# Decoder layer with routed experts: the experts' tile table spread over partitions, all expert weights loaded without waits, 71 tiles, and another split of the last stage

**Profiler page.** How to read it: one execution, slowest core, us unless ns; L and a number is a source line. 1 busy time by engine, 2 the same in 40 slices (tenths; PEclk the granted TensorE clock), 3 DMA queues, 4 the chain that set the end, 5 groups by cost and what they waited for, 6 DMA issues and landing times.

```text
span 718.0 us, 21100 instructions
## 1 busy us (share of the span) xinstructions
PE 633.0 (88%) x6511; PEld 545.1 (76%) x6558; DVE 454.9 (63%) x1619; ACT 378.8 (53%) x971; POOL 285.4 (40%) x453
## 2 busy tenths in 40 slices
PE   4999999999679999999999986699999999999920
PEld 4999999998458777777777775478888888888810
DVE  3557777776646787787877775844444544444445
ACT  2355555555245565565565654655554555554516
POOL 8157666765100223332223434213333434333433
PEclk9999999999699999999999999999999999999975
DMA  7999991001786465665555522811111111111155
GB/s 212 211 197 202 197 198 36 0 0 32 169 201 134 129 155 140 158 162 143 130 152 140 139 58 75 243 42 44 41 44 44 44 44 44 44 44 44 31 173 193
DMA packets 117835, 80.56 MB, mean 112 GB/s; under 512 B 43292, under 2 KB 106660, under 8 KB 117796
## 3 DMA queue, kind: packets, MB, share of 16 engines
q1 hardware_dynamic: 111204, 68.71, 42.8%
q0 software_dynamic: 4352, 8.99, 4.1%
q10 hardware_dynamic: 2240, 2.36, 0.9%
HBM read 40.06 MB, written 37.57 MB: 108 GB/s over the span
## 4 chain that ended last, share of the span: by engine, by line
PE 70%; DMA 8%; SPq 6%; DVE 6%; ACT 4%; issue 4%; ACTq 0%; POOL 0%; DVEq 0%; POOLq 0%
PE bank L1005 14%; PE bank L1021 9%; PE bank L750 6%; PE bank L1012 5%; PE bank L731 3%; PE bank L835 3%; PE bank L871 2%; PE bank L855 2%; SPq L449 2%; DMA stack<-scr 2%; PE bank L858 2%; PE bank L875 2%; DMA scr<-qk_part 2%; PE bank L776 2%; ACT f_o L1267 2%
## 5 line engine op out<-in xcount | busy, mean ns | idle before, releaser
L1443 DVE TENSOR_REDUCE mx<-bank 128x4 f32<-128x512 f32 x128 | 86.5, 686 | 46.8 <-PE bank L835 45.6
L1005 PE MATMUL bank<-w_all,xeh 128*128 x288 | 108.9, 419 | 0.0
L333 POOL TENSOR_TENSOR spare_pool<-minus_half 1x1 f32<-1x1 f32 x88 | 16.2, 184 | 231.1 <-DVE y_out L1613 116.6
L1163 ACT ACTIVATE pT<-bank 128x512 f32<-128x512 f32 x128 | 72.5, 592 | 43.3 <-PE bank L858 41.8
L654 POOL DMA_INDIRECT parts<-y_out,part_i x72 | 70.8, 983 | 31.8 <-issue 30.4
L1021 PE MATMUL bank<-w_all,hT 128*128 x576 | 76.3, 276 | 1.0 <-DVE y_out L1613 1.0
L1021 PEld LDWEIGHTS bank<-w_all,hT 128*128 128x128 f32 x576 | 70.0, 192 | 1.4 <-issue 1.4
L634 POOL DMA_INDIRECT slots<-row,slot_i x64 | 62.7, 979 | 19.5 <-issue 19.2
L1606 DVE TENSOR_TENSOR hid<-sg,bank 128x512 f32<-128x512 f32 x72 | 49.5, 687 | 29.5 <-ACT sg L1254 26.6
L1259 ACT ACTIVATE hT<-bank 128x512 f32<-128x512 f32 x72 | 43.0, 597 | 40.9 <-PE bank L1012 40.9
L1005 PEld LDWEIGHTS bank<-w_all,xeh 128*128 128x128 f32 x288 | 54.8, 190 | 11.0 <-issue 0.4
(11 more groups left out here) (252 smaller groups left out, 1700.6 us busy)
## 6 DMA issues: line engine op xcount, KB each, us to landing
stack<-scr SPq DMA_DIRECT2D x192, 96.0 KB
slots<-pad_rows SPq DMA_DIRECT2D x8, 2145.0 KB, 29.0
xs_in<-slots SPq DMA_DIRECT2D x72, 65.0 KB, 1.8
y_in<-parts SPq DMA_DIRECT2D x16, 256.0 KB, 5.6
scr<-qk_part SPq DMA_DIRECT2D x16, 192.0 KB, 2.3
scr<-qk_part SPq DMA_DIRECT2D x32, 96.0 KB, 2.4
x_nat<-in_x_dram SPq DMA_DIRECT2D x8, 256.0 KB, 5.6
a_in<-x_nat SPq DMA_DIRECT2D x16, 128.0 KB, 3.1
```

The costliest lines, as they stand in the source:

```text
L1005: last = pe.matmul(b[:, :], xx[q][:, :], mine[:, w + part, :], start=(z_ == 0), stop=(z_ == 2))
L1163: nc.scalar.activation(pT[j][:, g, :], bank[4 + g % 2][:, :], ACT.Exp, scale=HD ** -0.5).then_inc(p_r, 1)
L1443: nc.vector.tensor_reduce(mx[j][:, HG * g:HG * g + HG], bank[2 + g % 2][:, :].rearrange("p (h k) -> p h k", h=HG), AX_X, ALU.max).then_inc ...
```

**Timings so far.**

- median of three runs: 723.72 us (717.2 to 724.6)
- the profiled execution: 719.82 us, span 718.0 us
- TensorE busy: 633.0 us, 88%
- VectorE busy: 454.9 us, 63%
- ScalarE busy: 378.8 us, 53%
- GpSimd busy: 285.4 us, 40%
- first gate matmul of the tile loop: at 467.7 us
- last scatter issued: at 688.1 us

**Reference program.**

```python
router_logits = x @ router_w.T
routing_weights = softmax(router_logits)
top_k_weights, top_k_index = top_k(routing_weights, 2)
...
def expert_step(acc, ew):
    gw, uw, dw, w = ew            # [512,128], [512,128], [128,512], [tokens]
    hid = silu(x @ gw.T) * (x @ uw.T)
    return acc + w[:, None] * (hid @ dw.T)
...
x = layernorm(x + ffn(x))
```

**Modification.**

- The table is computed with one tile per partition; the running sum over the experts takes three additions of shifted rows. TensorE then turns the two columns (row and weight column) into rows on one partition, and one copy takes them to SBUF. The chain has 14 steps and stands behind the routing and expert 1, ahead of the low parts of expert 2.
- The weights of an expert lie side by side (`w_all[P, NE * 5 * F]`); experts 2 to 5 get their own landing buffers, and no load waits for a transpose. One semaphore counts an expert's three loads.
- Expert 0 is turned before the hand-over, expert 1 between the last halves, the others behind them; ScalarE loads its silu table ahead of expert 2.
- 71 tiles in place of 72; the loop still has 18 rounds of four.
- Last stage: TensorE adds the parts of blocks 0 and 1 of a group with the identity into a PSUM bank, VectorE those of blocks 2 and 3. The inverse deviation comes from ScalarE's square root and VectorE's reciprocal in place of GpSimd's power. The stores are issued from the sync queue.

```diff
-        NTILE = TOKENS * TOPK // P + NE
+        DEPTH = 4
+        NTILE = TOKENS * TOPK // P + NE - 1
+        ROUNDS = -(-NTILE // DEPTH)
+        NTAB = ROUNDS * DEPTH
...
-        w_all = sb("w_all", [P, 5, NE * F], F32R)
+        w_all = sb("w_all", [P, NE * 5 * F], F32R)
+        w_nat += [[sb(f"w_nat{k}{b}", [P, FC, P]) for k in range(3)] for b in range(2, NE)]
...
-            def load_w(k, e):
-                wait(sp, wn_tr, (e - 2) * 3 + k + 1)
...
+            def load_expert(e):
+                if e >= 6:
+                    sp.wait_ge(wn_ld[e - 6], 48)
+                for k in range(3):
...
+                    sp.dma_start(w_nat[e][k][:, :, :], src).then_inc(wn_ld[e % 6], 16)
...
             for g in range(NG):
                 load_y(g)
+            for g in range(NG):
+                sp.wait_ge(f_n, g + 1)
+                sp.dma_start(out_rows[:, g, :, :], f_o[g % NQ][:, :, :]).then_inc(f_w, 16)
...
-            for g in range(NG):
-                pool.wait_ge(f_v, g + 1)
-                nc.gpsimd.tensor_tensor(f_r[g % NQ][:, :], f_ve[g % NQ][:, :], minus_half4[:, :], ALU.pow).then_inc(f_rr, 1)
...
-            finish_and_turn(half, turn_experts)
-            turn_experts(range(3, NE))
+            rounds_of_pairs(pe, half, lambda: turn_expert(0))
             hand_over(pe)
+            for i in range(1, 4):
+                last_half(half, i)
+                turn_expert(i)
+            turn_table()
+            for e in range(4, NE):
+                turn_expert(e)
...
+            for g in range(NG):
+                pe.wait_ge(f_ld[g % NQ], 16 + 32)
+                for k in range(TOPK):
+                    last = pe.matmul(bank[g][:, 0:2 * D], ident[:, :], y_in[g % NQ][:, k, 0:2, :], start=(k == 0), stop=(k == TOPK - 1))
+                last.then_inc(f_pe, 1)
...
+            rounds_of_pairs(act, half, lambda: turn_expert(0))
             hand_over(act)
+            last_half(half, 1)
+            last_half(half, 2)
+            turn_expert(1)
+            last_half(half, 3)
             nc.scalar.preload_act_table_set("silu_and_others")
+            for e in range(2, NE):
+                turn_expert(e)
...
+            nc.scalar.preload_act_table_set("sqrt_and_others")
+            def rstd(g):
+                act.wait_ge(f_v, g + 1)
+                nc.scalar.activation(f_s[g % NQ][:, :], f_ve[g % NQ][:, :], ACT.Sqrt).then_inc(f_rr, 1)
...
+            for g in range(NG):
+                rstd(g)
+                if g:
+                    normalise_out(g - 1)
+            normalise_out(NG - 1)
...
-            link(nc.vector.memset(start[:, 0:1], 0.0))
-            for e in range(NE):
-                link(nc.vector.tensor_tensor(start[:, e + 1:e + 2], start[:, e:e + 1], ntile[:, e:e + 1], ALU.add))
+            for i, by in enumerate((1, 2, 4)):
+                link(nc.vector.tensor_tensor(sums[i + 1][:, 4:4 + NE], sums[i][:, 4:4 + NE], sums[i][:, 4 - by:4 - by + NE], ALU.add))
...
-            link(nc.vector.tensor_tensor(passed[:, :, :], start[:, None, 1:NE + 1].to_broadcast([1, NTILE, NE]),
-                                         tile_no[:, :, None].to_broadcast([1, NTILE, NE]), ALU.is_le))
+            link(nc.vector.tensor_tensor(passed[:, :], sums[3][:, 4:4 + NE], tile_no[:, 0:1].to_broadcast([P, NE]), ALU.is_le))
...
-            turn_experts(range(5, NE))
+            turn_expert(2)
+            dve.wait_ge(tab_ps, 1)
+            nc.vector.tensor_copy(tile_tab[:, :, :].rearrange("o i t -> o (i t)"), bank[0][0:1, 2 * P:4 * P]).then_inc(tab, 1)
+            for e in range(3, NE):
+                turn_expert(e)
...
-                nc.vector.tensor_tensor(fin[q][:, :, :], y_in[q][:, 0, :, :], y_in[q][:, 1, :, :], ALU.add).then_inc(f_c, 1)
+                nc.vector.tensor_tensor(fin[q][:, :, :], y_in[q][:, 0, 2:4, :], y_in[q][:, 1, 2:4, :], ALU.add).then_inc(f_c, 1)
...
+                nc.vector.reciprocal(f_r[q][:, :], f_s[q][:, :]).then_inc(f_rc, 1)
```

More of the change, by code:

```diff
@@ L39 @@
 C2N = 9
-C3N = 11
+C3N = 10
 RT = 15
-TABN = 19
+TABN = 14
 def build(nc, t, out):
@@ L117, in build @@
         FC = F // P
-        w_nat = [[sb(f"w_nat{k}{b}", [P, FC, P]) for b in range(2)] for k in range(3)]
+        w_nat = [[sb(f"w_nat{k}{b}", [P, FC, P]) for k in range(3)] for b in range(2)]
         pad_rows = sb("pad_rows", [P, 2 * NE, WIDE])
@@ L211, in build @@
         parts = nc.dram_tensor("parts", (TOKENS * TOPK + 2 * NE * P, D), F32, kind="Internal").ap()
[L212 to L224, removed]
+        tile_no = sb("tile_no", [P, 1])
+        ntile = sb("ntile", [P, NE])
+        sums = [sb(f"sums{i}", [P, 4 + NE]) for i in range(4)]
+        e_part = sb("e_part", [P, NE])
+        coef = sb("coef", [P, NE])
+        passed = sb("passed", [P, NE])
+        passed_c = sb("passed_c", [P, NE])
+        tile_e = sb("tile_e", [P, 1])
+        tile_r = sb("tile_r", [P, 1])
+        tile_rc = sb("tile_rc", [P, 2])
+        tile_tab = sb("tile_tab", [1, 2, P], I32)
+        tile_row, tile_col = tile_tab[:, 0, :], tile_tab[:, 1, :]
         experts_ws = ExitStack()
         own.append(experts_ws)
-        w_all = sb("w_all", [P, 5, NE * F], F32R)
-        wg, wu, wd = (w_all[:, 0, :], w_all[:, 1, :]), (w_all[:, 2, :], w_all[:, 3, :]), w_all[:, 4, :].bitcast(F32)
-        DEPTH = 4
+        w_all = sb("w_all", [P, NE * 5 * F], F32R)
+        w_nat += [[sb(f"w_nat{k}{b}", [P, FC, P]) for k in range(3)] for b in range(2, NE)]
         xs_in = [sb(f"xs_in{q}", [P, WIDE]) for q in range(DEPTH)]
@@ L246, in build @@
         y_in = [sb(f"y_in{q}", [P, TOPK, 4, D]) for q in range(NQ)]
-        fin = [sb(f"fin{q}", [P, 4, D]) for q in range(NQ)]
+        fin = [sb(f"fin{q}", [P, 2, D]) for q in range(NQ)]
         f_st = [sb(f"f_st{q}", [P, 4, 6]) for q in range(NQ)]
@@ L251, in build @@
         f_r = [sb(f"f_r{q}", [P, 4]) for q in range(NQ)]
+        f_s = [sb(f"f_s{q}", [P, 4]) for q in range(NQ)]
         f_b = [sb(f"f_b{q}", [P, 4]) for q in range(NQ)]
@@ L259, in build @@
         s_win = sem("w_in_loaded")
-        s_xl = [sem(f"x_loaded{g}") for g in range(NB // 4)]
+        s_xl = f_ld = [sem(f"x_or_parts_loaded{g}") for g in range(NB // 4)]
         s_pool = sem("pool_consts")
@@ L295, in build @@
         rt, r_ex, r_cnt, r_slot, sc_d = sem("rt_chain"), sem("r_ex"), sem("r_cnt"), sem("r_slot"), sem2("scattered")
-        tab = sem("table_chain")
-        wn_ld = [sem2(f"wn_ld{k}") for k in range(3)]
+        tab, tab_ps = sem("table_chain"), sem("table_turned")
+        wn_ld = [sem(f"expert_loaded{b}") for b in range(6)]
         wn_tr, wn_hi, wn_taken = sem("wn_tr"), sem("wn_hi"), [sem(f"wn_taken{k}") for k in range(3)]
@@ L302, in build @@
         p_sc = [sem(f"parts_scattered{q}") for q in range(DEPTH)]
-        f_ld = [sem(f"f_loaded{q}") for q in range(NQ)]
-        f_mom = sem("f_moments")
+        assert NQ == NB // 4
+        f_mom, f_pe, f_rc = sem("f_moments"), sem("f_summed_by_pe"), sem("f_inverted")
         f_c, f_v, f_rr, f_bb, f_n, f_w = sem("f_summed"), sem("f_v"), sem("f_rr"), sem("f_bb"), sem("f_n"), sem("f_written")
@@ L312, in hand_over, with w_part @@
             eng.wait_ge(early_done, 5)
-        turned = ((bank[2], bank[3], bank[4]), (bank[5], bank[6], bank[1]))
+        turned = ((bank[1], bank[2], bank[3]), (bank[4], bank[5], bank[6]))
         C0 = D
+        def w_part(x, i):
+            return w_all[:, (5 * x + i) * F:(5 * x + i + 1) * F]
         def wait(eng, s, v):
@@ L347, in tiles, with rounds_of_pairs @@
             rounds(0)
-            with eng.Fori(1, NTILE // DEPTH - 1) as turn:
+            with eng.Fori(1, ROUNDS - 1) as turn:
                 rounds(turn)
-            rounds(NTILE // DEPTH - 1)
-            rounds(NTILE // DEPTH)
-        def rounds_of_pairs(eng, half):
+            rounds(ROUNDS - 1)
+            rounds(ROUNDS)
+        def rounds_of_pairs(eng, half, turn_first):
             def a_round(n, p, turn):
@@ L365, in rounds_of_pairs @@
                 a_round(n, n % 2, n // 2)
+            turn_first()
             last_half(half, 0)
@@ L371, in last_half @@
             half(n, n % 2, n // 2, i % 2, lambda k: 0 <= n + k < NPAIR)
[L373 to L377, removed]
         def pair_at(n, p, turn, k):
@@ L392, in pairs, with summed @@
             body(NPAIR - 1, 1, False, False, NPAIR // 2 - 1)
+        def summed(g, b):
+            return bank[g][:, b * D:(b + 1) * D] if b < 2 else fin[g % NQ][:, b - 2, :]
         @block.sync
@@ L469, in _ @@
             srcs = [t["L0_ffn_gate_w"], t["L0_ffn_up_w"], t["L0_ffn_down_w"]]
-            def load_w(k, e):
-                wait(sp, wn_tr, (e - 2) * 3 + k + 1)
[L474 to L478, removed]
+            def load_expert(e):
+                if e >= 6:
+                    sp.wait_ge(wn_ld[e - 6], 48)
+                for k in range(3):
+                    if k < 2:
+                        src = srcs[k][e:e + 1, :, :].rearrange("e (c f) d -> f (e c) d", c=FC)
+                    else:
```

(122 more changed lines are left out.)

10 lines of the change are left out of this document (4 added, 6 removed).

**Predicted.** It took full weight-load queues to bound the passage, TensorE the tile loop and ScalarE the last stage. Savings of 4.5 + 2.9 + 0.7 = 8.1 us from 723.7 gave 715.6 us, range 709 to 721.

**After the run.** Faster: a run takes 0.8% less time than it did.

The kernel took 716.01 us (median, 713.16 to 721.62) in place of 723.75 us (717.2 to 725.97), 20 runs each. The ratio is 0.992 with a 95% interval of 0.9895 to 0.9945: 5.8 us less, between 4.0 and 7.6 us. Each kernel spreads over 8 us, so single times say little, and the parts of the gain are read from stretches of one trace of each kernel. The profiled execution of after took 716.73 us, its span is 714.9 us.

The account below looks back on a forecast made before the run.

Parts of the forecast that it names:

- The passage: Between attention and experts: last expert's weights land near 460, first gate matmul near 463.3, 4.5 us saved.
- The last stage: End of the kernel, paced by ScalarE: 1.9 us a group in place of 2.07, first group 0.5 us later, net 0.7 us saved.
- The likeliest class: Whole kernel's time: faster by over 1%, chance 0.58; within 1% had 0.37, slower 0.05.
- The sum of 8.1 us: Whole kernel: 4.5 us between attention and experts, 2.9 us in the tile loop, 0.7 us in the last stage.
- the function load's move: Between attention and experts: ScalarE's function table load of 1.28 us moves out of the end, part of 4.5 us saved.
- Expert 0 ahead of the hand-over: At the hand-over: turning expert 0 before it shifts the hand-over later by perhaps 0.8 us.
- The tile: Tile loop, set by TensorE at 3.0 us a tile: one tile fewer saves 2.9 us.
- the layout changes no matmul: Tile loop: the new layout of the weights changes no matmul; no cost was put on it.
- The two terms: Last stage: a faster pace saves 1.2 us in seven groups, TensorE's sum delays the first group by about 0.5 us.
- The side against: Transfers bound the middle, hand-over costs 1 us, TensorE's slow sums pace the last stage, 4 us longer: 725.8 us, no gain.

**Why the prediction was right on the time and wrong on where it comes from.**

**Main cause.** The gain of 5.8 us (4.0 to 7.6) is a sum of three. One tile fewer is the part that was isolated best: alone it made the kernel before 3.0 us faster (1.2 to 4.9), 2.9 us in the trace. The passage from the attention to the experts gave 3.1 us in the pair of traces (26.6 to 23.5 us from the hand-over to the first gate matmul), less 0.5 us that the hand-over lost. The last stage gave 0.8 us. A longer round of the tile loop took 0.8 us back. The sum of the traces is 3.1 - 0.5 + 2.0 + 0.8 = 5.4 us. The passage's term is the least certain: the kernel before with 71 tiles has the old passage too, and took 1.0 us more for it.

**The time.** Forecast 715.6 us, measured 716.0 us; by the ratio 718.0 us. Both lie in the range of 709 to 721 us. That the medians agree within 0.4 us is in part luck: their difference is 7.7 us, the gain by the ratio 5.8 us. The likeliest class was a gain of over 1%; the measured one is 0.8%. The sum of 8.1 us was too large, and by its terms:

**The passage: said 4.5 us net, was 2.6 us.** This is the step that failed. It put the last expert's landing near 460 us and the first gate matmul near 463.3 us, which is 4.4 us ahead of the 467.7 us of before. Gate began at 467.42 us. About half of these 4.1 us is a later hand-over, the other half is the passage: 23.5 us from the hand-over to gate, where the prediction's numbers make 21.4 us. The weights were not what was missed. The last load landed at 462.5 us, 18.6 us behind the hand-over (said 18.1), and the last expert was ready at 465.2 us, 21.3 us behind it. The prediction treated the weights as the last thing to arrive, and the rows were. Their chain is three waits in a row: the routing's last scatter, issued at 457.55, landed at 462.8 us while the queues were full of weights; then the sync queue took 2.6 us to read two row numbers and to issue two row loads, as gate stands behind the turning of the second tile's rows; then 1.9 us for these rows to land. With 12 of the 18 weight loads left out, and all work of the engines kept, the scatter landed 2.3 us behind its issue in place of 5.2 us, rows could be asked for 3.3 us behind it in place of 6.3 us, and the first weighted rows were scattered 2.3 us sooner. So the weights' transfers hold up the scatter that the same stage waits for.

They did so in the kernel before too. There the eight scatters behind the hand-over landed 4.8 us after their issue in the median, and it cost nothing, since the sync queue stood waiting for the table up to 462.3 us. The shorter table laid this wait bare. DMA issues of the kernel before, 440 to 470 us:

```profile
slots<-row,slot_i POOLq DMA_INDIRECT x8, 4.8
```

Of the later hand-over, 2.3 us were there before expert 0. They need not be the change's: with the 71 tiles alone, and code up to the hand-over unchanged, it came 3.4 us later than before, at 444.5 us.

What the passage's gain is made of: with the loads waiting for transposes again the first weighted rows came 0.9 us later; with the long table 1.2 us later; with the table's chain and the function load at their old places, no change (0.1 us). The prediction had named the function load's move as a gain; it is none, since the wait that ends last is the scatter's landing. If these parts can be added, about 1 us of the 3.1 us is not placed. That turning expert 0 ahead of the hand-over brings it is likely but was not tried alone, and traces of equal code differ by 0.4 to 1.0 us in this stretch.

**Expert 0 ahead of the hand-over: said 0.8 us, was 0.5 us.** From one counting matmul to the next across the hand-over: 11.94 us before, 12.45 us after. In three more kernels with the same code there it was 12.4 us too, but in two it was 14.0 and 14.1 us: with the 12 loads left out, and with the long table. In these two the granted clock of TensorE had fallen ahead of expert 0 (0.79 in 426 to 434 us and 0.76 in 432 to 439 us, where the kernel after had 1.00 in 429 to 436 us), and a group of 32 matmuls took 1.9 to 2.0 us in place of 1.1 us. So in a single execution this term can be 2 us.

**The tile: said 2.9 us, the loop gave 2.0 us.** The tile was right: alone it took 2.9 us from the loop. But "the layout changes no matmul" did not mean that the loop stays: a round of four tiles takes 12.15 us in place of 12.10 us, 0.8 us in 17 rounds. In the kernel after TensorE's one idle time in a round, ahead of the transposes behind the reading of four tiles' columns, is longer. The longest in 500 to 660 us:

```profile
553.02 0.65 PE L1030 MATMUL bank<-ident,hid 128*128 128x128 f32 x4 [0.54 <-issue]
```

In the kernel before the same wait was 0.48 or 0.49 us:

```profile
552.96 0.65 PE L1012 MATMUL bank<-ident,hid 128*128 128x128 f32 x4 [0.49 <-issue]
```

In the kernel after it was 0.50 to 0.54 us, so it makes about 0.03 of the 0.05 us a round; the rest is not placed. The 71 tiles alone kept 12.10 us, so the three tiles of the last round are not the reason. All six kernels with the change's loop took 12.13 to 12.17 us. Whether it is the weights' layout or the table's place in memory was not separated.

**The last stage: said 0.7 us, was 0.8 us,** and 1.1 us by the trace of the kernel with the old last stage. The two terms were both too small and cancelled, which is luck: the pace fell from 2.07 to 1.80 us a group (said 1.9), which is 1.9 us in seven, and the first group came 1.2 us later (said 0.5). TensorE's first sum took 2.08 us (said 1.7) at a granted clock of 0.50, the 1.2 GHz level, after 6.7 us of idling. The second ran at the same level up to 696 us, and the first group's reciprocal stood behind it: VectorE took it up 2.2 us after the square root was done.

**The side against** (the weights' transfers bound the middle and TensorE's sums at the lower clock pace the last stage: no gain, 725.8 us) did not come: TensorE's sums came out of the low clock (1.13 us each from 699.5 on) and paced nothing.

The Trainium skill, "DMA: Bandwidth & Descriptors", section "Anatomy of one DMA — SWDGE (gpsimd) path", puts the fixed cost of a transfer that GpSimd issues at about 2 us, most of it completion. The trace agrees: with 12 of the weight loads left out, the routing's last scatter (65 KB) landed 2.3 us after its issue. The same page, section "Queues, rings and completion order", says that a DMA engine takes turns between its queues, packet by packet. The trace of the kernel after agrees: from 457.5 to 462.5 us packets of GpSimd's queue (0.23 MB) moved beside those of the sync queue (1.11 MB). The 0.23 MB are about three and a half scatters of 65 KB: the last one and most of the three before it. So GpSimd's queue was slowed and not held to the end. The last one landed at 462.8 us, 0.3 us behind the last weights.

**What to carry to other kernels.**

When a chain of work is made shorter, look for the waits that it had covered: here a small scatter, slow beside the weights' transfers before and after, became the wait that ends last once the table was ready earlier. Behind "the last load lands" count every step up to the first instruction that needs it, one by one. And measure what a whole unit of work less is worth first: one tile of 72 brought 3.0 us, about as much as the whole reordering of the passage (3.1 us, less 0.5 us at the hand-over).

**What the runs showed of the hardware.**

- A scatter of 65 KB by GpSimd landed 5.2 us behind its issue with the queues at over 300 GB/s for most of that time; with 12 of the 18 weight loads left out it landed after 2.3 us, and the row load that waits for it was issued after 3.3 us.
- The sync queue took 1.1 us from the scatter's landing to the issue of the first row load, whose address it reads from SBUF, and 1.5 us more to the second.
- With eighteen loads of 256 KB issued from 443.9 to 456.0 us the queues moved 310 GB/s in 445 to 455 us. The 264 GB/s of before in the same stretch was not their limit: before reached 337 GB/s in 450 to 460 us.
- The twelve steps of the table's chain took 2.6 us in all at up to 128x8 elements on all partitions, about 0.2 us each; the four long ones on one partition (576 elements) had taken 0.75 us each.
